# Lag convolution: the last five of sixteen lag blocks convolved directly instead of by even, odd and summed halves

### Which function is being tuned?

```python
X = jnp.fft.rfft2(x, s=(2 * l1, 2 * l2), axes=(-3, -2))
Y = jnp.einsum('...hwi,ijhw->...hwj', X, H_full)
y = jnp.fft.irfft2(Y, s=(2 * l1, 2 * l2), axes=(-3, -2))
return y[..., :l1, :l2, :]          # l1 = l2 = 128
...
x = x + _L0_conv_ref(_gn(x), L0_conv_h0, L0_conv_numerators, L0_conv_denumerator)
...
x = x + _L3_conv_ref(_gn(x), L3_conv_h0, L3_conv_numerators, L3_conv_denumerator)
```

### What does the change do?

The halves are used only for the first 11 of 16 lag blocks. The last five are convolved directly: the even and the odd filters of a block are each multiplied with even and odd rows in one matmul, which writes its two output phases in time order (every second element of PSUM) into an accumulator of its own, `direct`; the odd filters are shifted by one element. DVE adds that accumulator to the outputs from position 88 on. POOL sums and ACT turns only the first 11 blocks of the summed filters. A group has 172 matmuls where it had 192. The clearing of the first group's special slots is done in two parts, and the points of progress that release loads are numbered anew.

```diff
-    POINTS, HALVES_DONE = 12, 8
-    SPREAD = (0, 1, 2, 4, 5, 6, 8, 9)
+    NEAR = 11
+    FAR_AT, FAR = 2 * LAGS * NEAR, L - 2 * LAGS * NEAR
+    POINTS, HALVES_DONE = 11, 6
+    SPREAD = (0, 1, 2, 3, 5, 6, 7, 8)
...
+        direct = [ps(f"direct{k}", [128, B, FAR + 2]) for k in range(2)]
...
         def filters_of(k, phases, lower, column, first):
 
-            some = filt[64 * lower:64 * lower + 64, k, phases, :, column]
+            some = filt[64 * lower:64 * lower + 64, k, phases, :, column, 0:4 * (NEAR if phases.start == SUM else KB)]
...
             def product(k, phase):
-                for kb in range(KB):
+                for kb in range(NEAR):
                     for s in range(4):
                         rows = total[:, k, B * s:B * s + B] if phase == SUM else shifted[:, k, s, :, phase]
                         mm = nc.tensor.matmul(
                             acc[k % 2][phase][32 * s:32 * s + 32, 0:B, LAGS * kb:HALF],
                             filt[:, k, phase, :, :, 4 * kb + s].rearrange("p j c -> p (j c)"),
-                            rows[:, :, 0:HALF - LAGS * kb], start=kb == 0, stop=kb == KB - 1)
-                    if kb % 4 == 3:
+                            rows[:, :, 0:HALF - LAGS * kb], start=kb == 0, stop=kb == NEAR - 1)
+                    if kb % 4 == 3 or kb == NEAR - 1:
                         mm.then_inc(progress, 1)
+
+            def far_product(k):
+
+                for phase in (EVEN, ODD):
+                    for kb in range(NEAR, KB):
+                        opens = phase == EVEN and kb == NEAR
+                        n, at = HALF - LAGS * kb + opens, 2 * LAGS * (kb - NEAR) + phase
+                        for s in range(4):
+                            mm = nc.tensor.matmul(
+                                direct[k % 2][32 * s:32 * s + 32, :, at:at + 2 * n].rearrange("p b (t q) -> p b q t", q=2),
+                                filt[:, k, phase, :, :, 4 * kb + s].rearrange("p j c -> p (j c)"),
+                                shifted[:, k, s, :, :, 0:n], start=opens, stop=phase == ODD and kb == KB - 1)
+                    mm.then_inc(progress, 1)
...
                     if k == 0:
-                        pe.wait_ge(cleared, 2)
+                        pe.wait_ge(cleared, 4)
...
                 product(k, EVEN)
                 product(k, ODD)
+                far_product(k)
                 pe.wait_ge(turned, 2 * (RING * n + k) + 2)
                 pe.wait_ge(rows_summed, RING * n + k + 1)
                 product(k, SUM)
...
-                nc.gpsimd.tensor_tensor(filt[0:64, k, SUM], filt[0:64, k, EVEN], filt[0:64, k, ODD], ALU.add).then_inc(filt_summed, 1)
+                even, odd_, both_ = (filt[0:64, k, phase, :, :, 0:4 * NEAR] for phase in range(3))
+                nc.gpsimd.tensor_tensor(both_, even, odd_, ALU.add).then_inc(filt_summed, 1)
...
-                nc.vector.tensor_tensor(out[:, k, :, :, 1], acc_of(k, SUM), both[:, k % 2], ALU.subtract).then_inc(acc_out, 1)
+                nc.vector.tensor_tensor(out[:, k, :, :, 1], acc_of(k, SUM), both[:, k % 2], ALU.subtract).then_inc(parted, 1)
+                late = out[:, k].rearrange("p b t q -> p b (t q)")[:, :, FAR_AT:]
+                dve.wait_ge(parted, RING * n + k + 1)
+                nc.vector.tensor_tensor(late, late, direct[k % 2][:, :, 0:FAR], ALU.add).then_inc(acc_out, 1)
```

More of the change, by code:

```diff
@@ L702, in convolve @@
             "filt_summed", "rows_summed", "turned", "cleared"))
-        progress, odd_out, both_ready, acc_out = (sem(n) for n in ("progress", "odd_out", "both_ready", "acc_out"))
+        progress, odd_out, both_ready, parted, acc_out = (sem(n) for n in ("progress", "odd_out", "both_ready", "parted", "acc_out"))
         stored = [sem(f"stored{k}") for k in range(RING)]
@@ L817, in dc_and_nyquist @@
                 dve.wait_ge(filt_summed, 1)
[L818 to L823, removed]
+                for n, (phases, at) in enumerate(((slice(0, 3), slice(0, 4 * NEAR)), (slice(0, SUM), slice(4 * NEAR, 4 * KB)))):
+                    slot = [[filt[64 * lower:64 * lower + 64, 0, phases, :, c, at].rearrange("p h j (n s) -> p (h j) n s", s=4)[:, :, :, 0]
+                             for c in range(2)] for lower in range(2)]
+                    nc.vector.tensor_copy(slot[1][1], slot[0][1]).then_inc(cleared, 1)
+                    nc.vector.memset(slot[1][0], 0.0)
+                    dve.wait_ge(cleared, 2 * n + 1)
+                    nc.vector.memset(slot[0][1], 0.0).then_inc(cleared, 1)
             nc.vector.memset(odd[:, :, :, 0:1], 0.0)
```

### What did one profiled run look like?

How to read it: one execution, slowest core, us unless ns; L and a number is a source line. 1 busy time by engine, 2 the same in 40 slices (tenths; PEclk the granted TensorE clock), 3 DMA queues, 4 the chain that set the end, 5 groups by cost and what they waited for, 6 DMA issues and landing times. The chain is left out here.

```text
span 3662.4 us, 90426 instructions
## 1 busy us (share of the span) xinstructions
PE 3278.0 (90%) x39560; PEld 2702.0 (74%) x39560; DVE 1547.4 (42%) x1872; ACT 1712.5 (47%) x1763; POOL 1340.9 (37%) x1002
## 2 busy tenths in 40 slices
PE   4999998669999779999999999999989978699997
PEld 3888888559998756666678776676678754499997
DVE  6777776311110243344764544443674454201111
ACT  2566655345655144444554544444454421455550
POOL 6777775046655011222370000221270000366660
PEclk9999999889999889999999999999999988899998
DMA  0233333587776532121133331221222353877675
GB/s 17 71 116 117 116 105 128 185 204 182 180 181 159 134 114 92 47 92 69 69 104 98 109 127 46 92 70 69 76 86 64 96 147 40 213 186 182 178 185 149
DMA packets 259208, 429.68 MB, mean 117 GB/s; under 512 B 27479, under 2 KB 105817, under 8 KB 257369
## 3 DMA queue, kind: packets, MB, share of 16 engines
q1 hardware_dynamic: 247050, 402.99, 39.5%
q10 hardware_dynamic: 11792, 21.12, 1.6%
HBM read 306.59 MB, written 114.29 MB: 115 GB/s over the span
## 5 line engine op out<-in xcount | busy, mean ns | idle before, releaser
L138 PE MATMUL m_bank<-xn,w 128*128 128x512 f32 x1536 | 619.5, 403 | 30.5 <-DVE m_store L1531 11.7
L759 PE MATMUL c_acc<-c_shifted,c_filt 128*32 128x176 f32 (+8 forms) x16384 | 573.9, 295 | 78.1 <-DVE c_filt L823 50.8
L759 PEld LDWEIGHTS c_acc<-c_shifted,c_filt 128*32 128x32 f32 x16384 | 559.7, 165 | 89.8 <-issue 86.1
L140 PE MATMUL m_bank<-xn,w 128*128 128x512 f32 x1536 | 603.2, 393 | 0.0
L139 PE MATMUL m_bank<-xn,w 128*128 128x512 f32 x1536 | 603.1, 393 | 0.0
L790 POOL TENSOR_TENSOR c_filt<-c_filt 64x2048 f32<-64x2048 f32 x64 | 357.8, 5591 | 609.9 <-DMA c_filt<-filters_dram 609.9
L129 ACT ACTIVATE w<-raw_weights 128x2048 fp32r<-128x2048 f32 x96 | 373.0, 3887 | 100.9 <-PE m_bank L140 100.9
L138 PEld LDWEIGHTS m_bank<-xn,w 128*128 128x128 f32 x1536 | 291.4, 190 | 171.3 <-issue 74.2
L133 DVE TENSOR_TENSOR w<-raw_weights,w 128x2048 fp32r<-128x2048 f32 x86 | 334.3, 3887 | 158.8 <-ACT w L129 158.8
L140 PEld LDWEIGHTS m_bank<-xn,w 128*128 128x128 f32 x1536 | 291.1, 189 | 63.0
L139 PEld LDWEIGHTS m_bank<-xn,w 128*128 128x128 f32 x1536 | 291.8, 190 | 60.2 <-issue 2.5
(11 more groups left out here) (176 smaller groups left out, 6558.3 us busy)
## 6 DMA issues: line engine op xcount, KB each, us to landing
c_shifted<-spectrum_dram SPq DMA_DIRECT2D x256, 270.0 KB, 4.1
filters_dram<-f_stage SPq DMA_DIRECT2D x128, 512.0 KB, 3.9
c_filt<-filters_dram SPq DMA_DIRECT2D x256, 256.0 KB, 5.0
raw_weights<-in_L_conv_Wq SPq DMA_DIRECT2D x16, 2048.0 KB, 8.0
raw_weights<-in_L_conv_Wk SPq DMA_DIRECT2D x16, 2048.0 KB, 8.1
raw_weights<-in_L_conv_Wv SPq DMA_DIRECT2D x16, 2048.0 KB, 8.1
m_qf<-in_L_conv_Wout SPq DMA_DIRECT2D x128, 256.0 KB, 3.9
spectrum_dram<-s_rows SPq DMA_DIRECT2D x128, 136.0 KB, 2.4
```

The lines of the kernel that those rows point to most:

```text
L138: pe.matmul(out, w[0], x[0], start=first, stop=False)
L140: return pe.matmul(out, w[1], x[0], start=False, stop=last)
L759: mm = nc.tensor.matmul(acc[k % 2][phase][32 * s:32 * s + 32, 0:B, LAGS * kb:HALF], filt[:, k, phase, :, :, 4 * kb + s].rearrange("p j c - ...
```

### How fast was the old version?

| | |
|---|---|
| median of 3 runs | 3656.94 us (3644.88 to 3675.76) |
| span of the profiled execution | 3662.4 us |
| granted TensorE clock, mean | 0.960 |
| matmuls of the first convolution | 787.4 us or earlier to about 1217 us |
| matmuls of the second convolution | 3183.5 us to about 3603 us |
| PE busy in 3250 to 3350, 3350 to 3450, 3450 to 3550 us | 96.05, 95.08, 96.00 us of 100 |
| DMA busy share there, GB/s | 0.73, 0.70, 0.73; 185, 178, 188 |
| DMA busy share in 950 to 1000 us, GB/s | 0.77, 194 |

### Did it help?

The edit saved 1.6% of the run time.

The changed kernel takes 3598.9 us (median, 3595.79 to 3614.42); the kernel before took 3666.02 us beside it. The ratio is 0.984, with a 95% interval of 0.9805 to 0.9876: 45 to 71 us faster. The profiled executions are 67.8 us apart (3662.4 and 3594.6 us).

A forecast was written before the change was run, and what follows sets the result against it. The prediction took TensorE to bound the convolution stages: 3.0 us of sets removed and 2.2 us added save 0.8 us in each of 64 groups, 52 us, smaller terms left out, giving about 3605 us, between 3580 and 3645.

The forecast's parts named there:

- TensorE sets the pace there: Both convolution stages: TensorE is busy 95 to 97% of the time and bounds them, while DVE and ACT wait.
- A small set pays for instructions, 0.2 us: Third product: each of the six sets from 96 to 16 columns costs an estimated 0.2 us, for instructions, not columns.
- Ten new sets cost 2.2 us where fifteen cost 3.0: Each group on TensorE: ten direct sets replace fifteen small ones, saving 0.8 us, 52 us in 64 groups.
- Transfers have room: Data transfers: they move as much as before, 70 to 77% busy, with room for 6% more.
- DVE's addition is off the path: DVE in each group: the extra addition falls where DVE waits, and a second accumulator is free.
- Shorter sums give 2 us back at the start, clearing costs 1: Start of each stage: shorter POOL filter sums save about 2 us, extra clearing returns 1; left out of the total.
- Writes to every second element could run at half rate: Direct sets' PSUM writes: ten sets would cost 3.5 us, time 3688 us; slower by over 1% had chance 0.06.

### Why the time was forecast right, and what the step to it got wrong

The forecast was 3605 us (3580 to 3645), faster by over 1% with a chance of 0.64; the kernel takes 3598.9 us, 0.984 of before. The time was right. The gain was 67 us and not 52; the time came nearer than the gain because the kernel before took 3666 us beside it and not 3657. Of the mechanism that was to bring the gain, fewer and wider matmuls on TensorE, the runs show about a quarter. In what follows, a group is four frequency slots (64 groups in all), it makes three products of even rows, odd rows and their sums, and a set is one lag block of a product, four matmuls side by side on four strips of the array.

**The main cause.** In the convolution stages TensorE waited again and again for its own instructions, which come in blocks of 256 (16 KB) and came late beside the data transfers. With a quarter of the filter and row transfers, and the same matmuls and instructions, the kernel before took 3588.6 us, 67.5 us less; 360 us of its stages then held 89 to 90 blocks instead of 79 to 81, and PE had no idle time left in them. The change cuts a group from 3.0 blocks to 2.7 and makes its matmuls wider, so a block's own array time rises from 4.0 us (12.05 us / 3.0) to 4.4 us (11.8 us / 2.7), near the 4.5 us in which blocks came. In the profiled executions a group fell from 13.40 to 12.35 us (means without the first two groups of each stage and two that ran in part at a granted clock of 0.50). Free of waits, with light transfers, it takes 12.05 and 11.79 us. So the time over the free time fell from 1.35 to 0.56 us: 0.8 us of the 1.05 us that a group gained is waiting, and 0.26 us is array time, 17 us in 64 groups. Of the 73 us by which the two stages of the profiled executions differ, these groups are about 61 us; the rest is some 6 us of the lower clock in the execution before and 5.5 us in the first two groups of each stage.

**"TensorE sets the pace there."** It was busy 95 to 97% of the time, DVE and ACT waited for it, and both were off the path. But the 3 to 5% of idle time marked "issue" were the visible part of a limit. The rest lay between overlapping records, which the busy time covers: the kernel's 12.05 us of array time stood against 13.4 us.

**"A small set pays for instructions, 0.2 us."** This is the step that was mis-sized. I took all of the third product's 4.4 us as array time, gave 3.0 us to the ten wide sets and 1.3 us (it is 1.4) to the six narrow ones. With light transfers a whole product takes 4.02 us. Free of waits the sets of 80 to 16 columns take 0.13 to 0.14 us each, and 0.165 us at 96. The 0.2 us held the waits for instruction blocks, which happened to fall on narrow sets: with wide and narrow lag blocks taking turns the same waits fell on sets of 96 to 160 columns, and the kernel took the same time (ratio 0.9985).

**"Ten new sets cost 2.2 us where fifteen cost 3.0."** Free of waits the ten new sets, which make both output phases at once, take 1.9 us (the medians with light transfers: 293 and 318 ns, then twice 218, 165, 126 and 122 ns) against 2.05 us (three times 0.68), so less than 0.2 us is saved and not 0.8; somewhat more is gained at the steps to the next product. One width was read wrongly as well: the second direct block is 128 columns wide and not 136, since the extra column only opens the first. The lost waits, 0.8 us a group, filled the gap, and the forecast of 0.8 us came out near the measured total of 1.05 us by an error and an omission that nearly cancelled. That is luck. It could have failed easily: with the direct blocks left out altogether and only twenty matmuls fewer, the kernel before lost 0.75 us of array time a group (shortest groups 12.05 to 11.3 us), gained 50 us and kept its waits.

**"Transfers have room."** They had room for their own bytes: TensorE never waited for rows or filters in the steady groups. They did not leave room for the instructions. Once an instruction packet has started it takes about as long as with light transfers (1.11 us mean against 1.04), but it starts later: from 800 to 1140 us, a median of 178 instructions that have landed are then left for TensorE with the full transfers, at the least 48, and with a quarter of them 218, at the least 184. What holds the start of the packet back no run shows.

**"DVE's addition is off the path."** Right: it takes 0.32 us and DVE then waits over 6 us.

**"Shorter sums give 2 us back at the start, clearing costs 1."** About right, and small: the waits of TensorE for the first cleared filters, 25.6 and 25.2 us before, were 22.7 and 26.7 us after, 0.7 us less a stage. The first group of each stage became 3.0 and 3.1 us shorter and the second 0.3 and 0.4 us longer, which is 0.6 us a stage more than two steady groups gained.

**"Writes to every second element could run at half rate."** No: a record takes 274 ns against 273 ns at 128 columns.

**What stays open.** Why twenty matmuls fewer without direct blocks still waited 1.3 us a group, twice as long as the changed kernel with as many instructions. Its blocks hold less array time (11.3 us / 2.7 is 4.2 us against 4.4), which points the right way, but blocks came at 4.7 us there and not at 4.5. So the 4.5 us are no fixed pace, and no run explains the difference.

### What carries over to other kernels?

Where a long unrolled run of short matmuls stands beside heavy transfers, count the instructions of TensorE, divide by 256, and look at how much array time a block holds. Here blocks with 4.0 us of array time came every 4.5 us beside transfers at 0.72 of their engines, and in time for all of their 4.0 us beside transfers at 0.22. Where blocks are late in this way, wider matmuls of the same number are nearly free (1.1 us more array time in a group cost 0.1 us), and reordering does nothing. Taking narrow matmuls away gave only their own array time; doing the same work in fewer and wider ones took waits away too. The signs are idle time marked "issue" where no semaphore is waited for, means far above medians for one shape, and stalls that fall on one place of 256 instructions. A cost of a small matmul that is read as the remainder of a measured stretch has these waits in it; take the median step from one lag block to the next.

### What did the runs show of the hardware that was not expected?

- Adding 1.1 us of array time to a group of 13.4 us cost nothing measurable (ratio 1.0016), since the instruction blocks came every 4.5 us in either case.
- Instruction blocks are held up by data: 79 to 81 blocks in 360 us with 180 GB/s beside them, and 89 with 68 GB/s, where the array was the limit. A stall ends 1.2 to 1.8 us after the block's packet has ended.
- TensorE's instructions are fetched little ahead: at the end of a packet at most 510 that have landed are left to begin, in all traces of the convolution stages, and when the next packet starts the median left in the kernel before is 178 with the full transfers and 218 with light ones (256 for each packet, less the instructions begun).
- Satisfied waits between two matmuls are not free: three of them at each of 84 places, 84 more instructions in all, lengthened a group by 2.8 us, 33 ns a place, although only the seven widest blocks of each product had them; the kernel took 175 us more.
- A set of four matmuls on four strips of 32 columns costs 1.65 ns a column down to 96 columns (405 ns at 240, 192 ns at 112, 165 ns at 96), and then, in a row of narrow ones, 0.12 to 0.14 us whatever its width.
